# A graph kernel whose token mixer is spread over nine groups of the first edge gather

## The chip, the cores and the metric

One core of one Trainium2 chip. The metric is the device time of one execution in microseconds; three timed runs of the kernel before are shown, and one profiled execution beside them. The core's engines run side by side, each through its own queue in order: TensorE (PE, with its weight loads as PEld), VectorE (DVE), ScalarE (ACT), GpSimd (POOL) and SyncE (SP).

## The reference, cut to what matters

Two layers over 3125 nodes with 256 features, each a graph step, a mixer and an expert network, with LayerNorms between. The change lies in layer 0, before its expert network:

```
xn = layernorm(x)
neigh = segment_sum(edge_weight * xn[src], dst)
y = leaky(xn @ W1.T + b1 + (neigh + neigh * xn) @ W2.T + b2, 0.2);  gnn = y / |y|
h = relu(batchnorm(conv(logmap0(xn))))
s = pointwise(depthwise(h));  q, k, v = split(scaled [h, s], 3);  q, k = relu(q), relu(k)
out = (v k) q / (sum(v) + eps)
mix = expmap0(w_res(logmap0(expmap0(out))) + b_res)
x = x + gnn + mix
```

There are 50000 edges, ordered by `dst`. With a sequence of one position the mixer's attention is a product inside blocks of 32 channels. logmap0, expmap0 and proj scale a row by a function of its length, so every row of the mixer needs the sum of squares of its 1536 features (here **the total**) and of its 512 outputs.

## The kernel before, in words

Nodes lie in T = 25 tiles of 128. Edges are cut into GR = 98 **groups** of 512, gathered from the last to the first. For group `g` POOL issues C = 4 indirect DMAs of 128 rows each into one of B = 4 buffers (`read_rows`); DVE writes four one-hot tiles of 128x80 (`window0`); ACT scales them by the edge weights (`weigh`); PE multiplies rows by one-hots (`gather_pe`, 8 float32 products and 4 bfloat16 ones) into PSUM bank 5 or 6 in turn; DVE adds the window of 80 nodes to the sums `ACC` (`add_window`). A gather waits until the add of two groups before is done.

The whole of layer 0 before the expert network is one program by **steps**, the same `for g in range(STEPS0)` in the PE, ACT and DVE blocks: step g holds group g and whatever tables of step numbers put beside it. No scheduler moves anything: each engine runs its own list in order, and semaphores hold it where a result of another is needed. Beside the groups stand:

- steps 0 to 8: the rows scaled for the convolution (`scaled_tile`, three tiles a step), then the batch norm's sums.
- the **mixer of a tile**, from step 12 on, in quarters that `MSTEP` spreads evenly: `mixer_conv` and `mixer_relu` (ACT, which also squares the result); `mixer_second` (six products of the depthwise and pointwise weights, L1197, and the first two block sums, L1200), which ACT copies out of PSUM at once; in the next quarter `mixer_sums` (the other block sums L1207, and the total L1210) beside DVE's `mixer_products` (two multiplications, L1627 and L1628, and the reduction L1629 of 12x128 squares to 128); then `mixer_divide` (bound L1635, sum L1638, reciprocal L1639, two multiplications L1641 and L1642), beside ACT's `mixer_eps` (L903); in the last quarter `mixer_out` (the residual weights L1215, the lengths L1219, for which ACT squares the quotient in L910), which ACT copies out (L912).
- the **node part** of a tile (`node_input`, `node_rows` L1233 and L1235, `node_output` L1655 and L1656), at step N0.
- six **parts** of 5, 5, 5, 5, 4 and 1 tiles, in which DVE and ACT take roots and scale, add and normalise the rows of all their tiles (`part_norms` to `part_sums`, L1662 to L1728), in ten consecutive steps, and PE transposes them (`turn_part_row` L1250).

In the DVE's list a step runs `window0(g + 1)`, then mixer, node and part work, and `add_window(g)` at its end. In ACT's list `weigh(g + 1)` comes first. Two steps' one-hots have room. Three lines to follow a wait by:

```
pe.wait_ge(S("mix_sq"), o + 1)    # in mixer_sums: waits for DVE's reduction of the same step
v.wait_ge(S("mix_sums"), o + 1)   # in mixer_divide: waits for that total
pe.wait_ge(S("mix_osq"), o + 1)   # in mixer_out: waits for ACT's squares of the same step
```

## Time and profile before

| | |
|---|---|
| timed runs | 2015.89, 2008.18, 2014.52 us, median 2014.52 us |
| profiled execution, its own time | 2014.03 us |
| its span | 2012.0 us |
| mean granted TensorE clock | 0.846 |
| busy over the span | PE 79%, PEld 72%, DVE 49%, ACT 32%, POOL 48% |

A row of the profile names engine, line of the kernel, operation, and what is written from what is read; DVE and ACT rows give partitions x elements. PE's float32 products appear as two records each. Busy time of PE is modelled and overlaps by a little from one row to the next, so a stretch is best read from start to start. The granted clock is 1.00 where PE runs at 2.4 GHz and 0.50 where it runs at 1.2 GHz. Idle time is given with the line that ended it.

### The profile page before, as it was taken

The numbers are of one execution on the slowest core, as the hardware profiler recorded it, in microseconds if no ns is written. First come the engines' busy times: TensorE is split into PE (matmuls) and PEld (weight loads), VectorE is DVE, ScalarE is ACT, GpSimd is POOL, SyncE is SP. The second block draws the span as 40 slices with busy tenths as digits, with TensorE's granted clock in tenths as the row PEclk, the third lists the DMA queues.
The fourth block names the chain that finished last, engine by engine and source line by source line (L and its number), as shares of the span: only waits on it lengthen the run. The fifth ranks groups of instructions, "written<-read, shape, count | busy, mean of one in ns | idle before, by whom it ended". The sixth has DMA issues, their size and how long they took to land. (4 is left out here: it accounts for less than half of the span.)

```text
span 2012.0 us, 29368 instructions
## 1 busy us (share of the span) xinstructions
PE 1584.3 (79%) x10110; PEld 1455.1 (72%) x10110; DVE 985.4 (49%) x2778; ACT 645.5 (32%) x1860; POOL 973.6 (48%) x970
## 2 busy tenths in 40 slices
PE   2988886877867867289975999989899855999970
PEld 1988876866866767267754898989888844999960
DVE  7336555665565656522335556633323237333337
ACT  3334353443444443324334121112112110333322
POOL 4645553553544533160003766677777733555522
PEclk9988886877878878589996677799899967999985
DMA  6322221221222211010004323334344355222223
GB/s 206 90 71 74 77 77 47 69 78 43 77 63 65 80 53 53 6 48 0 0 0 153 105 81 88 90 110 119 105 119 119 107 211 163 69 69 72 69 100 140
DMA packets 87206, 169.35 MB, mean 84 GB/s; under 512 B 20304, under 2 KB 49275, under 8 KB 87070
## 3 DMA queue, kind: packets, MB, share of 16 engines
q0 software_dynamic: 43776, 119.60, 20.5%
q1 hardware_dynamic: 42945, 47.39, 7.2%
q8 instruction: 79, 1.29, 0.3%
q10 hardware_dynamic: 348, 0.60, 0.1%
q14 instruction: 58, 0.47, 0.1%
HBM read 145.82 MB, written 21.70 MB: 83 GB/s over the span
## 5 line engine op out<-in xcount | busy, mean ns | idle before, releaser
L417 POOL DMA_INDIRECT work<-xn_table,tables x392 | 378.1, 965 | 396.4 <-PE PS L434 271.0
L417 POOL DMA_INDIRECT work<-xs_table,tables x392 | 380.9, 972 | 332.2 <-issue 300.0
L430 PE MATMUL PS<-work 128*128 128x80 f32 x3136 | 444.5, 304 | 39.1 <-DVE work L1890 18.4
L430 PEld LDWEIGHTS PS<-work 128*128 128x128 f32 x3136 | 433.8, 220 | 48.7 <-issue 21.0
L443 DVE TENSOR_TENSOR big<-big,PS 128x240 f32 (+1 forms) x196 | 71.0, 362 | 352.2 <-PE PS L430 183.4
L873 ACT ACTIVATE work<-work,tables 128x80 f32<-128x80 bf16 x392 | 108.9, 355 | 174.7 <-DVE work L1732 174.5
L1037 ACT ACTIVATE work<-PS,work 128x128 f32<-128x128 f32 x200 | 56.3, 372 | 221.6 <-PE PS L1355 221.5
L1455 PEld LDWEIGHTS PS<-tables,work 128*128 128x128 f32 x1024 | 122.0, 196 | 2.7 <-issue 1.1
L1082 ACT ACTIVATE work<-PS,f0r 128x128 f32<-128x128 f32 x256 | 73.2, 369 | 156.2 <-PE PS L1455 156.2
L1455 PE MATMUL PS<-tables,work 128*128 128x128 f32 x1024 | 122.3, 279 | 0.7 <-DVE work L2112 0.7
L1467 PE MATMUL PS<-work 128*128 x512 | 119.4, 379 | 0.0
L1355 PE MATMUL PS<-work 128*128 128x128 f32 x800 | 109.3, 302 | 1.7 <-DVE work L1900 1.7
L1355 PEld LDWEIGHTS PS<-work 128*128 128x128 f32 x800 | 107.3, 218 | 2.6 <-DVE work L1900 1.9
L1215 PE MATMUL PS<-work 128*128 128x256 f32 x200 | 67.6, 497 | 51.6 <-DVE work L1642 51.6
L1467 PEld LDWEIGHTS PS<-work 128*128 128x128 f32 x512 | 92.3, 190 | 14.2
L819 POOL DMA_INDIRECT expert_rows<-tables,zeros x64 | 63.2, 987 | 72.6 <-DVE tables L2123 63.0
L1373 PE MATMUL PS<-work 128*128 128x256 f32 x400 | 94.8, 382 | 1.7 <-ACT work L1037 1.7
L813 POOL DMA_INDIRECT work<-token_rows,zeros x64 | 62.8, 981 | 61.0 <-PE PS L1445 47.4
L1215 PEld LDWEIGHTS PS<-work 128*128 128x128 f32 x200 | 46.9, 246 | 61.9 <-DVE work L1642 54.1
L1307 PE MATMUL PS<-work 128*128 128x256 f32 x400 | 87.6, 380 | 3.5 <-ACT work L576 3.5
L567 PE MATMUL PS<-big,work 128*128 x320 | 89.1, 440 | 0.0
L1307 PEld LDWEIGHTS PS<-work 128*128 128x128 f32 x400 | 75.6, 190 | 16.1 <-issue 6.0
(420 smaller groups left out, 2750.2 us busy)
## 6 DMA issues: line engine op xcount, KB each, us to landing
big<-in_f_w SPq DMA_DIRECT2D x1, 8192.0 KB, 25.7
work<-in_f_w SPq DMA_DIRECT2D x1, 8192.0 KB, 35.2
work<-expert_rows SPq DMA_DIRECT2D x5, 1280.0 KB, 10.9
work<-xn_table,tables POOLq DMA_INDIRECT x392, 2.8
work<-xs_table,tables POOLq DMA_INDIRECT x392, 2.8
xn_table<-MB SPq DMA_DIRECT2D x5, 640.0 KB, 3.3
xs_table<-MB SPq DMA_DIRECT2D x5, 640.0 KB, 3.3
token_rows<-MB SPq DMA_DIRECT2D x5, 640.0 KB
```

The source lines that it names most:

```text
L417: nc.gpsimd.indirect_dma_start(out=gath[:, g % B, j, :], out_offset=None, in_=dram, in_offset=bass.IndirectOffsetOnAxis(ap=idx[:, GR - 1 - ...
L430: ins = nc.tensor.matmul(PS[:, 5 + g % 2, k * W:(k + 1) * W], gath[:, g % B, j, k * P:(k + 1) * P], oh[:, g % 2, j, :], start=j == 0, stop ...
L443: nc.vector.tensor_tensor(into, into, v3(PS[:, 5 + g % 2, 0:planes * W], W), ALU.add).then_inc(S("added"), 1)
L567: ins = nc.tensor.matmul(PS[:, 4 + n % 4, 0:HALF], w[k], rhs(k, c * CH + h * HALF), start=k == 0, stop=k == KD - 1)
L873: ins = nc.scalar.activation(oh[:, g % 2, j, :], oh16[:, g % 2, j, :], ACT.Copy, scale=ewt[:, GR - 1 - g, j:j + 1])
L1082: ins = nc.scalar.activation(ht[:, n % 2, m, :], PS[:, 2 + n % 2, m * P:(m + 1) * P], ACT.Relu, bias=b1s[:, n % 2, m:m + 1])
L1215: nc.tensor.matmul(PS[:, 2, 0:D], oo[:, j, :], wres[:, j, :], start=j == 0, stop=j == 3)
L1307: ins = nc.tensor.matmul(slot(u), f0h[:, e, k, u * P:(u + 1) * P], f0w2[:, e, k, :], start=(e, k) == (0, 0), stop=(e, k) == (TOPK - 1, 3))
L1355: ins = nc.tensor.matmul(up_slot(m), g1w1[:, k, m * P:(m + 1) * P], agg[:, o % 3, k, :], start=k == 0, stop=k == KD - 1)
L1373: ins = nc.tensor.matmul(down_slot(event), g1h[:, o % 2, m, :], g1w2[:, m, :], start=m == 0, stop=m == 7)
L1455: ins = nc.tensor.matmul(PS[:, 2 + n % 2, m * P:(m + 1) * P], w1s[:, n % 2, j, m * P:(m + 1) * P], xt[:, n % 2, j, :], start=j == 0, stop= ...
L1467: ins = nc.tensor.matmul(PS[:, 6 + n % 2, 0:D], ht[:, n % 2, m, :], e_w2[:, ds(e, 1), m, :].rearrange("p a f -> p (a f)"), start=False, st ...
```

## The change

Every piece of the mixer gets a table of its own, counted from the step SECOND of the tile's second product: convolution at -2, relu at -1, second product 0, ACT's copies +1, DVE's products +2, block sums +3, total and divide +4, ACT's squares of the quotient +5, the residual product +6. Tiles follow each other by 3 or 4 steps, so the pieces of up to three tiles stand in one step. The total and the residual product are no longer written to banks 3 and 2 but to the free columns of the gather's own bank, ahead of the group's products, and `sum` of the group releases them; DVE, not ACT, copies the residual rows (`mixer_rows`). Four additions take the place of the reduction. The quotient is written to `rr`, not over `oo`. `add_window(g)` moves to the front of DVE's step, `window0` and `weigh` run two groups ahead over a ring of three, and `weigh` moves behind ACT's mixer copies. The parts' pieces stand one or two steps apart instead of in consecutive steps; rows are scaled four tiles a step instead of three; the second layer's gather keeps its ring of two. The diff, cut to its core:

```diff
-SCALED = 3
+SCALED = 4
 FACTORS = -(-T // SCALED)
-MIX0 = FACTORS + 3
-MSTEP = [MIX0 + k * (GR - 1 - MIX0) // (4 * T - 1) for k in range(4 * T)]
-N0 = [max(DONE[o], MSTEP[4 * o + 3]) + 1 for o in range(T)]
+SECOND0, SECOND1 = FACTORS + 4, GR - 7
+SECOND = [SECOND0 + o * (SECOND1 - SECOND0) // (T - 1) for o in range(T)]
+CONV = [b - 2 for b in SECOND]
+RELU = [b - 1 for b in SECOND]
+SQUARE = SECOND
+EVICT = [b + 1 for b in SECOND]
+PRODUCTS = [b + 2 for b in SECOND]
+BLOCKS = [b + 3 for b in SECOND]
+TOTAL = [b + 4 for b in SECOND]
+DIVIDE = TOTAL
+LENGTH = [b + 5 for b in SECOND]
+MIXED = [b + 6 for b in SECOND]
+N0 = [max(DONE[o] + 1, SECOND[o] + 2) for o in range(T)]
 PARTS = ((0, 5), (5, 10), (10, 15), (15, 20), (20, 24), (24, 25))
 NPART = len(PARTS)
-PART0 = [N0[hi - 1] + 2 for lo, hi in PARTS]
-TURN0 = {}
+PART0 = [max(N0[hi - 1] + 1, MIXED[hi - 1]) for lo, hi in PARTS]
+TURN0, PARTSUM, step = {}, [], 0
 for p, (lo, hi) in enumerate(PARTS):
-    for o in range(lo, hi):
-        TURN0[o] = PART0[p] + 6 + (o - lo) // 2
-YRING = 10
-STEPS0 = PART0[-1] + 10
+    step = max(step, PART0[p] + 12)
+    for o in range(lo, hi, 2):
+        while step in N0 or step - 1 in N0:
+            step += 1
+        TURN0.update({a: step for a in range(o, min(o + 2, hi))})
+        step += 2
+    PARTSUM.append(TURN0[hi - 1] + 2)
+YRING = 8
+STEPS0 = PARTSUM[-1] + 1
+RINGS = (3, 2)
...
+        def mixed_rows(bank):
+            return bank[:, 3 * W:3 * W + D]
+
+        def mixed_scalars(bank):
+            return bank[:, 3 * W + D:3 * W + D + 2]
 
...
-            def mixer_out(o):
-                t = tile_at(o)
+            def mixer_length(o):
                 act.wait_ge(S("mix_o"), o + 1)
                 if o > 0:
-                    act.wait_ge(S("mix_ft"), o)
-                nc.scalar.activation(osq_, oo_, ACT.Square).then_inc(S("mix_osq"), 1)
-                act.wait_ge(S("mix_ft"), o + 1)
-                nc.scalar.activation(MB[:, t, :], PS[:, 2, 0:D], ACT.Copy)
-                nc.scalar.activation(sc[:, 0:2, t], PS[:, 2, D:D + 2], ACT.Copy).then_inc(S("mix_read"), 1)
+                    act.wait_ge(S("sum"), MIXED[o - 1] + 1)
+                nc.scalar.activation(osq_, rr_, ACT.Square).then_inc(S("mix_osq"), 1)
...
+                for o in range(T):
+                    if EVICT[o] == g:
+                        mixer_evict(o)
+                    if SQUARE[o] == g:
+                        mixer_square(o)
+                    if RELU[o] == g:
+                        mixer_relu(o)
+                    if TURN0[o] + 1 == g:
+                        copy_part_row(o)
...
-                        copy_part_row(o)
+                    if DIVIDE[o] == g:
+                        mixer_eps(o)
+                if g + 2 < GR:
+                    weigh(g + 2)
+                for o in range(T):
+                    if LENGTH[o] == g:
+                        mixer_length(o)
...
-                    pe.wait_ge(S("mix_read"), o)
+                    pe.wait_ge(S("mix_qv"), o)
+                for j in range(KQ):
+                    ins = nc.tensor.matmul(PS[:, 2 + j // 4, (j % 4) * P:(j % 4 + 1) * P], bd[:, j, :],
+                                           hh[:, o % 2, 2 + j, :], start=True, stop=True)
+                ins.then_inc(S("mix_s"), 1)
+
+            def mixer_blocks(o):
+                pe.wait_ge(S("mix_qv"), o + 1)
+                if o > 0:
                     pe.wait_ge(S("mix_o"), o)
-                for j in range(KQ):
-                    nc.tensor.matmul(PS[:, 2 + j // 4, (j % 4) * P:(j % 4 + 1) * P], bd[:, j, :],
-                                     hh[:, o % 2, 2 + j, :], start=True, stop=True)
                 for j in range(2):
-                    ins = nc.tensor.matmul(PS[:, 4, j * P:(j + 1) * P], blockones[:, :], hh[:, o % 2, 4 + j, :],
+                    nc.tensor.matmul(PS[:, 4, j * P:(j + 1) * P], blockones[:, :], hh[:, o % 2, 4 + j, :],
+                                     start=True, stop=True)
+                for j in range(2):
+                    ins = nc.tensor.matmul(PS[:, 4, (2 + j) * P:(3 + j) * P], blockones[:, :], ks[:, j, :],
                                            start=True, stop=True)
-                ins.then_inc(S("mix_s"), 1)
-
-            def mixer_sums(o):
-                pe.wait_ge(S("mix_qv"), o + 1)
-                for j in range(2):
-                    nc.tensor.matmul(PS[:, 4, (2 + j) * P:(3 + j) * P], blockones[:, :], ks[:, j, :],
-                                     start=True, stop=True)
+                ins.then_inc(S("mix_blk"), 1)
+
+            def mixer_total(o, bank):
                 pe.wait_ge(S("mix_sq"), o + 1)
-                nc.tensor.matmul(PS[:, 3, D:D + P], ones[:, :], sqsum, start=True, stop=True).then_inc(S("mix_sums"), 1)
-
-            def mixer_out(o):
+                nc.tensor.matmul(bank[:, 3 * P:4 * P], ones[:, :], sqsum, start=True, stop=True)
+
+            def mixer_out(o, bank):
                 pe.wait_ge(S("mix_o"), o + 1)
                 for j in range(4):
-                    nc.tensor.matmul(PS[:, 2, 0:D], oo[:, j, :], wres[:, j, :], start=j == 0, stop=j == 3)
-                nc.tensor.matmul(PS[:, 2, D + 1:D + 2], ff[:, 0, :], ident[:, 0:1], start=True, stop=True)
+                    nc.tensor.matmul(mixed_rows(bank), rr[:, j, :], wres[:, j, :], start=j == 0, stop=j == 3)
+                nc.tensor.matmul(mixed_scalars(bank)[:, 1:2], ff[:, 0, :], ident[:, 0:1], start=True, stop=True)
                 pe.wait_ge(S("mix_osq"), o + 1)
                 for j in range(4):
-                    ins = nc.tensor.matmul(PS[:, 2, D:D + 1], osq[:, j, :], ones[:, 0:1], start=j == 0, stop=j == 3)
-                ins.then_inc(S("mix_ft"), 1)
+                    nc.tensor.matmul(mixed_scalars(bank)[:, 0:1], osq[:, j, :], ones[:, 0:1], start=j == 0, stop=j == 3)
...
+                if 2 <= g < GR:
+                    pe.wait_ge(S("added"), g - 1)
+                for o in range(T):
+                    if TOTAL[o] == g:
+                        mixer_total(o, PS[:, 5 + g % 2, :])
+                    if MIXED[o] == g:
+                        mixer_out(o, PS[:, 5 + g % 2, :])
                 if g < GR:
                     gather_pe(pe, 0, g)
...
+                    if BLOCKS[o] == g:
+                        mixer_blocks(o)
+                    if SECOND[o] == g:
+                        mixer_second(o)
+                    if CONV[o] == g:
+                        mixer_conv(o)
...
-                if o > 0:
-                    v.wait_ge(S("mix_ft"), o)
-                    v.wait_ge(S("mix_sums"), o)
                 nc.vector.tensor_tensor(oo[:, 0:2, :], at[:, 6:8, :], at[:, 2:4, :], ALU.mult)
                 nc.vector.tensor_tensor(oo[:, 2:4, :], at[:, 8:10, :], at[:, 0:2, :], ALU.mult).then_inc(S("mix_r"), 1)
-                nc.vector.tensor_reduce(out=sqsum, in_=sq.rearrange("p j n -> p n j"), axis=AX.X, op=ALU.add)\
-                    .then_inc(S("mix_sq"), 1)
+                ch(nc.vector.tensor_tensor(sq[:, 0:6, :], sq[:, 0:6, :], sq[:, 6:12, :], ALU.add))
+                ch(nc.vector.tensor_tensor(sq[:, 0:3, :], sq[:, 0:3, :], sq[:, 3:6, :], ALU.add))
+                ch(nc.vector.tensor_tensor(sq[:, 0, :], sq[:, 0, :], sq[:, 1, :], ALU.add))
+                nc.vector.tensor_tensor(sqsum, sq[:, 0, :], sq[:, 2, :], ALU.add).then_inc(S("mix_sq"), 1)
+
+            def mixer_bound(o, bank):
+                nc.vector.tensor_scalar(ff[:, 0, :], bank[:, 3 * P:4 * P], 1.0 / A2, 1.0, ALU.mult, ALU.max)\
+                    .then_inc(S("mix_f"), 1)
 
             def mixer_divide(o):
                 at = hh[:, o % 2, :, :]
-                v.wait_ge(S("mix_sums"), o + 1)
-                nc.vector.tensor_scalar(ff[:, 0, :], PS[:, 3, D:D + P], 1.0 / A2, 1.0, ALU.mult, ALU.max)\
-                    .then_inc(S("mix_f"), 1)
                 v.wait_ge(S("mix_eps"), o + 1)
                 ch(nc.vector.tensor_tensor(rr, at[:, 6:10, :], ff[:, 2:3, :].to_broadcast((P, 4, P)), ALU.add))
                 ch(nc.vector.reciprocal(rr, rr))
                 v.wait_ge(S("mix_r"), o + 1)
-                ch(nc.vector.tensor_tensor(oo, rr, oo, ALU.mult))
-                nc.vector.tensor_tensor(oo, oo, PS[:, 4, :].rearrange("p (j n) -> p j n", n=P), ALU.mult)\
+                ch(nc.vector.tensor_tensor(rr, rr, oo, ALU.mult))
+                nc.vector.tensor_tensor(rr, rr, PS[:, 4, :].rearrange("p (j n) -> p j n", n=P), ALU.mult)\
                     .then_inc(S("mix_o"), 1)
+
+            def mixer_rows(o, bank):
+                t = tile_at(o)
+                nc.vector.tensor_copy(MB[:, t, :], mixed_rows(bank))
+                nc.vector.tensor_copy(sc[:, 0:2, t], mixed_scalars(bank)).then_inc(S("mix_read"), 1)
 
...
+            window0(1)
+            for t in range(SCALED):
+                scaled_row(t)
             for g in range(STEPS0):
-                if g + 1 < GR:
-                    window0(g + 1)
+                for o in range(T):
+                    if TOTAL[o] == g:
+                        v.wait_ge(S("sum"), g + 1)
+                        mixer_bound(o, PS[:, 5 + g % 2, :])
+                    if MIXED[o] == g:
+                        v.wait_ge(S("sum"), g + 1)
+                        mixer_rows(o, PS[:, 5 + g % 2, :])
+                if g < GR:
+                    add_window(v, 0, g)
+                if g + 2 < GR:
+                    window0(g + 2)
+                for o in range(T):
+                    if N0[o] - 1 == g:
+                        node_input(o)
...
+                    if DIVIDE[o] == g:
+                        mixer_divide(o)
+                    if PRODUCTS[o] == g:
+                        mixer_products(o)
...
                     if PART0[p] == g:
                         part_norms(p)
-                    if PART0[p] + 1 == g:
+                    if PART0[p] + 2 == g:
                         part_mixed(p)
-                    if PART0[p] + 2 == g:
+                    if PART0[p] + 4 == g:
                         part_lengths(p)
-                    if PART0[p] + 3 == g:
+                    if PART0[p] + 6 == g:
                         part_sum(p)
-                    if PART0[p] + 4 == g:
+                    if PART0[p] + 7 == g:
+                        part_node_sum(p)
+                    if PART0[p] + 8 == g:
                         part_variance(p)
-                    if PART0[p] + 5 == g:
+                    if PART0[p] + 10 == g:
                         part_rows(p)
-                    if PART0[p] + 9 == g:
+                    if PARTSUM[p] == g:
```

PE's list in one stretch, before: from the block sums of a tile to its residual product. `mix_sq` and `mix_o` come from DVE, `oh` from ACT's `weigh`, `added` from `add_window`.

```order
L1207 MATMUL PS<-work,blockones 128x128 [waits mix_qv]
L1207 MATMUL PS<-work,blockones 128x128
L1210 MATMUL PS<-work,ones 128x128 [waits mix_sq]
L1184 MATMUL PS<-MB,work 128x128 [waits mix_h]
L1184 MATMUL PS<-MB,work 128x128 x11
L430 MATMUL PS<-work 128x80 [waits added,rows1,oh]
L430 MATMUL PS<-work 128x80 x7
L434 MATMUL PS<-work,ones 128x80 x4
L430 MATMUL PS<-work 128x80 [waits added,rows2,oh]
L430 MATMUL PS<-work 128x80 x7
L434 MATMUL PS<-work,ones 128x80 x4
L1215 MATMUL PS<-work 128x256 [waits mix_o]
```

PE's list in the change: from the lengths of tile 0 (L1244) over a group (L448, L452), the block sums of tile 1 and the second product of tile 2 (L1217) to the total of tile 1 (L1235) and the next group.

```order
L1244 MATMUL PS<-ones,work 128x1 [waits mix_osq]
L1244 MATMUL PS<-ones,work 128x1 x3
L448 MATMUL PS<-work 128x80 [waits added,rows1,oh]
L448 MATMUL PS<-work 128x80 x7
L452 MATMUL PS<-work,ones 128x80 x4
L1226 MATMUL PS<-work,blockones 128x128 [waits mix_o,mix_qv]
L1226 MATMUL PS<-work,blockones 128x128
L1229 MATMUL PS<-work,blockones 128x128 x2
L1217 MATMUL PS<-work 128x128 [waits mix_qv,mix_h]
L1217 MATMUL PS<-work 128x128 x5
L1235 MATMUL PS<-work,ones 128x128 [waits mix_sq,added]
L448 MATMUL PS<-work 128x80 [waits added,rows2,oh]
```

The total stands one group or more behind the products it reads, and the next tile's products lie between; before, it stood right behind its own tile's second quarter.

DVE's list before: products and reduction, the node output of a tile, the add and one-hots of a group, and the bound of the same tile.

```order
L1627 TENSOR_TENSOR work<-work 128x256 [waits mix_sums,mix_ft,mix_qv]
L1628 TENSOR_TENSOR work<-work 128x256
L1629 TENSOR_REDUCE work<-work 128x128
L1655 TENSOR_TENSOR work<-PS,work 128x256 [waits n0_mm]
L1656 SCALAR_TENSOR_TENSOR work<-work 128x256 [waits dve]
L441 TENSOR_LOAD base [waits sum]
L441 ISA x2
L443 ISA
L443 TENSOR_TENSOR big<-big,PS 128x3x80
L1732 TENSOR_SCALAR work<-iota,tables 128x80 [waits added]
L1732 TENSOR_SCALAR work<-iota,tables 128x80 x3
L1635 TENSOR_SCALAR work<-PS 128x128 [waits mix_sums]
```

DVE's list in the change: the bound of a tile (L1654), the group's add (L461), the one-hots of two groups on (L1761), a node input, and the divide.

```order
L1654 TENSOR_SCALAR work<-PS 128x128 [waits sum]
L459 TENSOR_LOAD base [waits sum]
L459 ISA x2
L461 ISA
L461 TENSOR_TENSOR big<-big,PS 128x3x80
L1761 TENSOR_SCALAR work<-iota,tables 128x80 [waits added]
L1761 TENSOR_SCALAR work<-iota,tables 128x80 x3
L1676 SCALAR_TENSOR_TENSOR work<-big 128x256 [waits n0_mm]
L1660 TENSOR_TENSOR work<-work 128x512 [waits mix_eps]
L1661 RECIPROCAL work<-work 128x512 [waits dve]
L1663 TENSOR_TENSOR work<-work 128x512 [waits mix_r,dve]
L1664 TENSOR_TENSOR work<-work,PS 128x512 [waits dve]
```

The bound now waits for `sum`, the end of the group's products, and the add of the group no longer stands behind the mixer's work of its step.

ACT's list in the change, in the step ahead of a tile's second product: the relu of one tile (L906), which waits for the divide of the tile two before (`mix_o`), then the weighing of a group (L897), then the squares of that quotient (L935).

```order
L906 ACTIVATE work<-PS,work 128x128 [waits mix_o,mix_conv]
L906 ACTIVATE work<-PS,work 128x128 x5
L897 ACTIVATE work<-work,tables 128x80 [waits oh16]
L897 ACTIVATE work<-work,tables 128x80 x3
L935 ACTIVATE work<-work 128x512 [waits sum,mix_o]
```

Before, the relu ran in the step of the divide and the squares stood behind the weighing of a later step.

## Rows read from the trace of the kernel before

**Rows 1.** Windows: start:end, length, busy of PE, PEld, DVE, ACT, POOL (count), clock, DMA.
```profile
154.00:805.00 651.00, 501.15 (x3436) 475.94 (x3436) 393.16 (x848) 270.30 (x828) 313.53 (x324) 0.83 0.23 66
...
57.00:842.00 785.00, 605.28 (x4136) 571.08 (x4134) 448.88 (x1018) 317.52 (x969) 365.14 (x380) 0.83 0.22 64
```

**Rows 2.** Waits of 150 to 800 us: who waited, for whom, us in total, times, longest.
```profile
POOL work L417 <- PE PS L434: 245.9, 51, 13.5
...
PE PS L1215 <- DVE work L1642: 47.9, 18, 5.6
...
PE PS L1219 <- ACT work L910: 40.9, 14, 9.2
...
PE PS L1210 <- DVE work L1629: 30.6, 21, 2.7
```

**Rows 3.** Timeline of PE: the total (L1210) of four tiles, start and duration.
```profile
149.01 0.65 PE L1210 MATMUL PS<-work,ones 128*128 128x128 f32 x2 [2.72 <-DVE work L1629]
...
292.01 0.49 PE L1210 MATMUL PS<-work,ones 128*128 128x128 f32 x2 [1.10 <-DVE work L1629]
...
329.06 0.79 PE L1210 MATMUL PS<-work,ones 128*128 128x128 f32 x2 [2.72 <-DVE work L1629]
...
799.97 0.49 PE L1210 MATMUL PS<-work,ones 128*128 128x128 f32 x2 [1.07 <-DVE work L1629]
```

**Rows 4.** Timeline of PE at full clock: start and duration of each kind of product.
```profile
434.69 2.84 PE L1184 MATMUL PS<-MB,work 128*128 128x128 f32 x24
...
488.60 1.91 PE L430 MATMUL PS<-work 128*128 128x80 f32 x16
...
490.49 1.58 PE L1197 MATMUL PS<-work 128*128 128x128 f32 x12
491.91 0.61 PE L1200 MATMUL PS<-work,blockones 128*128 128x128 f32 x4
492.35 1.03 PE L1233 MATMUL PS<-work,big 128*128 128x256 f32 x4
...
511.89 1.99 PE L1215 MATMUL PS<-work 128*128 128x256 f32 x8 [1.08 <-DVE work L1642]
...
514.82 1.05 PE L1219 MATMUL PS<-ones,work 128*128 128x1 f32 x8 [0.82 <-ACT work L910]
```

**Rows 5.** Groups of DVE in 154 to 805 us: count, busy us, mean ns.
```profile
L1639 DVE RECIPROCAL work<-work 128x512 f32<-128x512 f32 x25 | 83.8, 3353 | 0.9
L1732 DVE TENSOR_SCALAR work<-iota,tables 128x80 bf16<-128x80 f32 x332 | 66.4, 272 | 2.1
L1629 DVE TENSOR_REDUCE work<-work 128x128 f32<-128x1536 f32 x24 | 66.1, 2754 | 0.0
L443 DVE TENSOR_TENSOR big<-big,PS 128x240 f32 x83 | 33.5, 404 | 101.0 <-PE PS L434 86.0 <-issue 11.4 <-DVE st L1701 2.3
...
L1642 DVE TENSOR_TENSOR work<-work,PS 128x512 f32<-128x512 f32 x24 | 16.5, 688 | 0.8
...
L1649 DVE SCALAR_TENSOR_TENSOR work<-big 128x256 f32<-128x256 f32 x24 | 10.2, 427 | 0.8
```

**Rows 6.** Groups of ACT in 154 to 805 us: count, busy us, mean ns.
```profile
L873 ACT ACTIVATE work<-work,tables 128x80 f32<-128x80 bf16 x332 | 92.4, 356 | 155.5 <-DVE work L1732 155.2
L882 ACT ACTIVATE work<-PS,work 128x128 f32<-128x128 f32 x144 | 52.7, 459 | 19.7 <-PE PS L1184 19.7
...
L910 ACT ACTIVATE work<-work 128x512 f32<-128x512 f32 x24 | 14.8, 617 | 7.9 <-DVE work L1642 7.9
```

**Rows 7.** Timeline of the first part: five row sums on DVE in one run.
```profile
305.49 2.07 DVE L1691 SCALAR_TENSOR_TENSOR X<-MB,sc,X 128x256 f32<-128x256 f32 x5
```

**Rows 8.** A window of the second layer's gather: PE busy throughout, its clock in the eighth place.
```profile
1174.00:1190.00 16.00, 16.00 (x72) 15.64 (x73) 10.90 (x39) 1.61 (x6) 10.88 (x12) 0.50 0.35 99
```

**Rows 9.** Timeline of PE at the lower clock: the same products as in rows 4.
```profile
421.62 3.68 PE L430 MATMUL PS<-work 128*128 128x80 f32 x16
...
809.20 3.78 PE L1215 MATMUL PS<-work 128*128 128x256 f32 x8 [3.61 <-DVE work L1642]
...
814.76 2.05 PE L1233 MATMUL PS<-work,big 128*128 128x256 f32 x4
```

108 lines of the change are left out of this document (35 added, 73 removed).

## The prediction

> **What bounds the kernel now.** The windows come first. Layer 0 up to its expert network takes the stretch from 57 to 842 us, 785 us of the span of 2012.0, and the mixer fills 154 to 805 us of it [rows 1]. There PE is busy for 501.15 of 651 us and its mean granted clock is 0.83, so it spends about a third of the time at 1.2 GHz; DVE is busy for 393.16 us. Neither is full, so the stretch is set by engines that wait for each other in turn. The waits, read next, say where [rows 2]: PE stands 47.9 us before the residual product L1215 until DVE's divide ends, 40.9 us before the lengths L1219 until ACT has squared the quotient, 30.6 us before the total L1210 until DVE's reduction ends. In all three the user stands right behind its producer in the step program. POOL waits 245.9 us for groups to end, so the gathers' DMAs are not the limit. The totals, one a tile, give the rhythm [rows 3]: 149.01 to 799.97 us are 24 intervals of **27.1 us**. Intervals with a part in them are longer: 292.01 to 329.06 us is 37.1 us. Seven such long ones average 35.1 us, the other seventeen 23.8 us.
>
> **The work of one tile in the change.** There are 80 steps for 24 tiles, 3.33 a tile. On PE at full clock, from start to start or less the overlap [rows 4]: a group 1.89 us (488.60 to 490.49), second product 1.4, two block sums 0.44 and so four 0.9, convolution 2.75, node product 2 x 0.87, residual product and lengths 1.9 + 0.9, total 0.3. Three tiles in ten steps make 49 us, or 16.4 us a tile. On DVE [rows 5]: the divide is 3.35 + 3 x 0.69, with gaps 5.5 us; add and one-hots 0.40 + 4 x 0.2, with a gap 1.3 us a group (a one-hot counts 0.272, but four in a row overlap). The new additions run over 768, 384, 128 and 128 columns. Between 256 columns (0.427) and 512 (0.688) a column costs 1.02 ns, so they are 0.95 + 0.56 + 0.30 + 0.30 = 2.1 us where the reduction took 2.75, and products with them 3.1 us. The copied residual rows add 0.43 + 0.17 = 0.6 us to DVE. So DVE's sum hardly moves: per tile 393.16/24 = 16.4, less 0.65, plus 0.6, with some 1.3 us of gaps about 17.6 us. That is above PE's 16.4: **if nothing waited, DVE would be the bound.**
>
> **What still waits.** I follow the list with these durations from the end of one divide to the end of the next.
> - First comes a common part. `add_window` and `window0` on DVE 1.2 us; `weigh` on ACT 1.1 us [rows 6], and behind it in ACT's queue the squares 0.6 us; PE's lengths 0.9 and the group behind them 1.9; with handoffs 6.0 us. The residual product itself (1.9) is over by then.
> - Then PE has to reach the next total and end that group: block sums, second product, total, group 4.55 us; or 3.1 us where the second product lies behind the total; or 8.2 us in a tile of four steps, which has one group and a node product more.
> - Then DVE: bound 0.3, add and one-hots 1.3, node input 0.4, divide 5.5, together 7.1 to 7.6 us.
>
> The three kinds alternate: 18.2, 16.3 and 21.9 us, mean 18.8. In two of three tiles the relu, six times 0.37 us, stands ahead of `weigh` in ACT's queue and waits for that divide: +0.9 us, mean 0.6. The step from the end of PE's products to DVE's use costs 0.2 more, twice: 0.4. That is **19.8 us a tile**, of which PE works 16.4 and waits three times for about 1 us. The saving against the 27.1 is what remains of the waits for divide, squares and reduction, which no longer add up one after another.
>
> **The sum.**
> - First total: steps 12 to 15 now lie between second product and total. One step less is spent before the mixer (a group, 1.9 us). From 149 us it moves to about 155: **+6**.
> - 24 intervals: 24 x 19.8 = 475 for 651: **-176**.
> - Parts: each has some 13 us of DVE work, in runs like the 2.07 us of five tiles [rows 7], now one run a step. A run behind a divide delays in full (2.4), others sink about half into DVE's 1 to 4 us waits; ACT's squares of the lengths, 6 us ahead of a `weigh`, and two table loads delay by another 3. I take 8 us a part, five parts: **+40**. The bounds are 3 (nearly all absorbed) and 20 us (what the long intervals cost now, 11.3 us x 7 over four parts).
> - Low clock: all the above is at 2.4 GHz. In the lower state a group takes 3.68 for 1.91 us, a node half 2.05 for 1.03 [rows 4, 9], so PE's 16.4 us become 31 and the tile 33, 13 us more. I take 15% of the time there, a tenth of the tiles: 24 x 0.1 x 13 = **+30**. Bounds: none, and today's third of the time, a quarter of the tiles, 74 us.
> - End: today the last tile's residual product starts at 809.20 us, behind the last group, and the last node product behind it at 814.76 [rows 9]; from the last total to the end of the stage at 842 it is 42 us. In the change that residual product runs ahead of the last group, which saves some 11 us of the tail, but divide, squares and group (7.6 + 6 us) now follow the last total in turn, where they took 5.5 us and more. About 41 us: **-1**.
> - Costed at nothing: DVE's taking the copies from ACT (in the sum above); scaling four tiles a step (PE is busy throughout there, and the total of its work is the same); the memory that moved; the second layer. The four DMAs of a group need about 5 us on POOL, 16.7 us a tile: covered by the 245.9 us of its waits, and by little more than 3 us a tile after. That cover is gone if the tile falls under 17 us.
>
> Together -101 us. The profiled execution took 2014.03 us (span 2012.0), 0.5 below the median of 2014.52. So 2014 - 101 = **1913 us**. A measurement of this kernel can tell about 0.5% (10 us) from no change.
>
> **Rivals.**
> 1. *The clock stays as low as now.* For it: no wait of PE vanishes whole, about six of 1 us remain in three tiles. Against it: the low stretches here follow waits of 4 to 6 us, such as the 3.61 us at 809.20 [rows 9], and the 1.08 us wait at 511.89 is followed by products at full speed [rows 4]. Price: 74 instead of 30, 1957 us. Chance 0.20. The Trainium skill, "TensorE: Matmul & The Clock Gate", section "A second HAM failure mode: psum-queue depth-cycling", says that short idle times between groups of matmuls, frequent enough, make the clock swing between its levels; by that rule this rival holds, and the row at 511.89 speaks against it.
> 2. *Slower.* The clock stays low for most of the stage, since a busy PE alone does not bring it back: in the second layer a stretch of 16 us ran at 0.50 although PE was busy all of it [rows 8]. At 13 us a tile, the gain of 101 plus the 30 already counted is used up when 42% of the tiles are low throughout. At 60% it is 187 us: 2014 - 101 - 30 + 187 = 2070 us. Against it: in the first layer the low stretches end sooner, as that with the group at 421.62 us [rows 9], which was over by 434.69 [rows 4]. Chance 0.05.
> 3. *Parts cost as much as now.* ACT's and DVE's queues are longer and `weigh` stands at the end of ACT's step, so each run of part work holds the group two steps on. 20 for 8 us, five times: +60, 1973 us. Chance 0.12.
> 4. *DVE is the bound and waits vanish.* PE runs ahead and the squares come in time. Then 17.6 us a tile with the parts in it: 24 x 17.6 = 422 for 651, -229, +5 at the ends: 1790 us. Against it: the squares stand behind a `weigh` that waits for DVE's add, and a ring of two banks holds PE. Chance 0.08.
> 5. *It does not do what it says:* the same waits under other names, 2014 us. 0.03.
>
> **How the numbers follow.** The forecast with its own bounds (parts 3 to 12, low clock 5 to 20% of the time) is 1885 to 1940 us, chance 0.52. To hold 8 in 10 the range goes from **1850**, into the cases between forecast and rival 4, to **1985**, past rivals 1 and 3. Faster by over 0.5%: 0.52 + 0.20 + 0.12 + 0.08 = 0.92; within: 0.03; slower: 0.05.
>
> **What would show it.** After the change the totals (L1235) lie 22 to 23 us apart in the mean with parts, 20 without; PE's waits before the residual product fall under 30 us, before the total to nearly none, before the lengths they remain, about 1 us each; DVE is busy for over 75% of the stage and keeps its 449 us; the mean clock of the stage is 0.9 or more. It is wrong if the stage's clock stays at 0.83 (rival 1), if the intervals with parts exceed the others by 10 us (rival 3), or if PE waits for `weigh` (L448 for L897) more than 40 us in all, which no term here has.

## The result, and the profile after

The changed kernel took 1916.32 us in the median (1912.62 to 1920.97, 4 runs), the kernel before beside it 2014.32 us: a ratio of 0.952, interval 0.949 to 0.955. The forecast was 1913 us. The profiled execution took 1920.97 us, its span is 1919.2 us with a mean clock of 0.858.

The windows of the changed kernel (columns as in [rows 1]): the whole stretch, the mixer, and what lies behind the last total.

```profile
57.00:741.00 684.00, 575.73 (x4130) 544.83 (x4128) 436.37 (x1135) 304.49 (x916) 386.78 (x379) 0.86 0.26 74
150.00:700.00 550.00, 465.47 (x3352) 443.14 (x3352) 383.10 (x959) 253.87 (x760) 336.77 (x326) 0.86 0.28 79
700.00:745.00 45.00, 19.63 (x99) 15.85 (x98) 25.34 (x74) 18.77 (x54) 0.00 (x0) 0.65 0.01 3
```

The stage ends at 745.8 us, when the expert network's first product starts, and not at 842. That is 96 us earlier and the whole gain, as the two profiled spans differ by 93 us. PE is now busy for 85% of the mixer where it was for 77%; the clock is 0.86 where it was 0.83 [rows 1], so PE still spends (1 - 0.86)/0.5 = 28% of the mixer's time at 1.2 GHz.

The waits of 150 to 700 us (who waited, for whom, us in total, times, longest), to be held against [rows 2]; POOL's L435 is the gather of a group, PE's L1240 the residual product and L1244 the lengths:

```profile
POOL work L435 <- PE PS L452: 123.1, 32, 10.4
...
PE PS L1240 <- DVE work L1664: 38.7, 21, 5.3
...
PE PS L1244 <- ACT work L935: 36.5, 20, 7.2
```

The wait of PE before the total is gone, and none before a group for the scaled one-hots (L448 for L897) has come in its place. The residual product still waits for the divide 38.7 us, and the lengths wait for ACT's squares 36.5 us, nearly once a tile. POOL's waits have halved: the gather is still covered.

The timeline of PE, from the first total (L1235) to the last, with a tile at the start of the stage between them:

```profile
152.62 0.39 PE L1235 MATMUL PS<-work,ones 128*128 128x128 f32 x2
...
229.02 1.97 PE L1240 MATMUL PS<-work 128*128 128x256 f32 x8 [1.47 <-DVE work L1664]
230.82 0.28 PE L1241 MATMUL PS<-ident,work 128*128 128x1 f32 x2
232.75 1.05 PE L1244 MATMUL PS<-ones,work 128*128 128x1 f32 x8 [1.64 <-ACT work L935]
233.66 2.27 PE L448 MATMUL PS<-work 128*128 128x80 f32 x16
235.72 0.47 PE L452 MATMUL PS<-work,ones 128*128 128x80 bf16 x4
235.99 1.20 PE L1226 MATMUL PS<-work,blockones 128*128 128x128 f32 x4
236.99 1.06 PE L1229 MATMUL PS<-work,blockones 128*128 128x128 f32 x4
237.84 1.88 PE L1217 MATMUL PS<-work 128*128 128x128 f32 x12
239.56 0.39 PE L1235 MATMUL PS<-work,ones 128*128 128x128 f32 x2
...
252.70 1.05 PE L1244 MATMUL PS<-ones,work 128*128 128x1 f32 x8 [0.87 <-ACT work L935]
253.61 1.99 PE L448 MATMUL PS<-work 128*128 128x80 f32 x16
...
699.71 0.39 PE L1235 MATMUL PS<-work,ones 128*128 128x128 f32 x2
```

Three things are to be seen. The 24 intervals fill 547.1 us, 22.8 us each, for the 27.1 of [rows 3]. The wait before the lengths is 0.87 us in this stretch, and 1.64 us in the kind of tile in which the relu stands ahead of the scaling in ACT's queue. There are three kinds, as tiles follow each other by 3, 3 and 4 steps, and the relu is ahead in one of them. And behind the two waits of 1.47 and 1.64 us products run at half speed: the block sums take 1.20 and 1.06 us, at full clock 0.69 and 0.61, and at 239.56 the speed is back. The windows of the same stretch (clock in the eighth place) show that the speed does not fall at the waits, but some 2.5 us behind them, and that PE is busy all the while:

```profile
233.60:234.80 1.20, 1.20 (x12) 1.20 (x12) 0.00 (x0) 0.26 (x1) 0.15 (x1) 1.00 0.43 123
235.40:238.40 3.00, 3.00 (x18) 3.00 (x18) 1.89 (x8) 0.18 (x1) 1.63 (x2) 0.50 0.09 22
238.80:239.60 0.80, 0.80 (x10) 0.80 (x9) 0.18 (x1) 0.53 (x3) 0.63 (x1) 1.00 0.27 56
```

No part is at work here; this low stretch of 3.4 us, from 235.2 to 238.6 us, belongs to the pattern of the tiles. The pair of waits need not be so long: behind 0.79 and 0.87 us (249.75 and 252.70) the clock was 0.50 from 255.7 to 259.1 us, but behind the like pair at 457.64 and 460.59 us it stayed at 1.00.

With a part in the step the lengths wait longer. The timeline of ACT and PE in the third part:

```profile
498.34 0.44 ACT L945 ACTIVATE work<-MB 128x256 f32<-128x256 f32 x1
...
503.97 1.10 ACT L897 ACTIVATE work<-work,tables 128x80 f32<-128x80 bf16 x4
504.97 0.61 ACT L935 ACTIVATE work<-work 128x512 f32<-128x512 f32 x1
...
505.64 1.86 PE L1244 MATMUL PS<-ones,work 128*128 128x1 f32 x8 [7.24 <-ACT work L935]
507.37 3.68 PE L448 MATMUL PS<-work 128*128 128x80 f32 x16
```

Ten squares of row lengths (L945, L947, 6 us) and the scaling of a group stand ahead of the squares that PE waits for; the wait is 7.24 us, and the group behind it takes 3.68 us, where at full clock it takes 1.91 [rows 4].

### The profile page after: what moved, and what is told of

Same layout as the page of the kernel before. It is cut to its first block and busy times, and to the rows that moved or that the text cites. A ratio compares the mean times of both kernels' runs of the same rounds, so it can differ in the third digit from the quotient of the medians.

```text
span 1919.2 us, 29521 instructions
## 1 busy us (share of the span) xinstructions
PE 1559.3 (81%) x10110; PEld 1431.9 (75%) x10110; DVE 975.5 (51%) x2903; ACT 634.8 (33%) x1810; POOL 996.1 (52%) x970
## 5 line engine op out<-in xcount | busy, mean ns | idle before, releaser
L435 POOL DMA_INDIRECT work<-xs_table,tables x392 | 381.4, 973 | 333.2 <-issue 299.5
L435 POOL DMA_INDIRECT work<-xn_table,tables x392 | 400.2, 1021 | 284.6 <-PE PS L452 153.3
L448 PE MATMUL PS<-work 128*128 128x80 f32 x3136 | 445.6, 304 | 36.0 <-DVE work L1928 17.4
L448 PEld LDWEIGHTS PS<-work 128*128 128x128 f32 x3136 | 434.4, 220 | 45.2 <-issue 20.0
L461 DVE TENSOR_TENSOR big<-big,PS 128x240 f32 (+1 forms) x196 | 71.1, 363 | 295.6 <-PE PS L448 186.5
L897 ACT ACTIVATE work<-work,tables 128x80 f32<-128x80 bf16 x392 | 109.1, 351 | 225.7 <-DVE work L1761 225.6
L1377 PEld LDWEIGHTS PS<-work 128*128 128x128 f32 x800 | 109.0, 222 | 2.7 <-DVE work L1938 1.9
L1489 PEld LDWEIGHTS PS<-work 128*128 128x128 f32 x512 | 92.3, 190 | 14.2
L1395 PE MATMUL PS<-work 128*128 128x256 f32 x400 | 94.8, 382 | 1.7 <-ACT work L1058 1.7
L1240 PE MATMUL PS<-work 128*128 128x256 f32 x200 | 57.1, 435 | 44.1 <-DVE work L1664 44.1
L1329 PE MATMUL PS<-work 128*128 128x256 f32 x400 | 87.6, 380 | 3.5 <-ACT work L600 3.5
L1329 PEld LDWEIGHTS PS<-work 128*128 128x128 f32 x400 | 75.6, 190 | 16.1 <-issue 6.0
L1661 DVE RECIPROCAL work<-work 128x512 f32<-128x512 f32 x25 | 83.8, 3353 | 0.9
```

Source lines behind the costliest of these rows:

```text
L435: nc.gpsimd.indirect_dma_start(out=gath[:, g % B, j, :], out_offset=None, in_=dram, in_offset=bass.IndirectOffsetOnAxis(ap=idx[:, GR - 1 - ...
L448: ins = nc.tensor.matmul(PS[:, 5 + g % 2, k * W:(k + 1) * W], gath[:, g % B, j, k * P:(k + 1) * P], oh[:, g % RINGS[layer], j, :], start=j ...
L461: nc.vector.tensor_tensor(into, into, v3(PS[:, 5 + g % 2, 0:planes * W], W), ALU.add).then_inc(S("added"), 1)
L897: ins = nc.scalar.activation(oh[:, g % RINGS[0], j, :], oh16[:, g % RINGS[0], j, :], ACT.Copy, scale=ewt[:, GR - 1 - g, j:j + 1])
L1329: ins = nc.tensor.matmul(slot(u), f0h[:, e, k, u * P:(u + 1) * P], f0w2[:, e, k, :], start=(e, k) == (0, 0), stop=(e, k) == (TOPK - 1, 3))
L1377: ins = nc.tensor.matmul(up_slot(m), g1w1[:, k, m * P:(m + 1) * P], agg[:, o % 3, k, :], start=k == 0, stop=k == KD - 1)
```

## The experiments

Four at a time ran on one chip beside the kernel before, so the ratio to it is what counts. Differences in us are differences of ratios times 2009 us, against the changed kernel's own ratio, 0.952, which came out again beside three of them. A ratio is known to about 0.003, so a difference of two to some 9 us.

> The changed kernel itself, as a measure for the kernels beside it: ratio to the kernel before 0.952, that is some 1911 us where the kernel before takes 2007. All theories: within 5 us of that, granted clock of 150 to 700 us 0.84 to 0.88.

Measured: 1914.47 us (1908.9 to 1915.84), ratio 0.9518.

**Squares of the quotient first in ACT's step.** `mixer_length` moves from the end of the step to its front:

```
                 if g == FACTORS + 2:
                     root_of(fn, bnu)
                     act.wait_ge(S("bn_set"), 1)
+                for o in range(T):
+                    if LENGTH[o] == g:
+                        mixer_length(o)
                 for o in range(T):
                     if EVICT[o] == g:
...
                     weigh(g + 2)
-                for o in range(T):
-                    if LENGTH[o] == g:
-                        mixer_length(o)
```

> ACT squares the quotient first in its step, ahead of the next tile's relu and of the weighing. Theory A (the loop runs through ACT's queue): PE's wait before the lengths, 0.9 us and 1.6 us with a relu ahead, goes away, 1 to 2 us a tile: 1916 - 33 = 1883 us (1865 to 1895). Theory B (PE's own work and its clock set the stage, short waits are not on the path): within 8 us of 1916.

Measured: 1883.54 us (1882.93 to 1889.23), ratio 0.939, 26 us less than the change, as theory A has it. The wait before the lengths is gone. From total to total a tile takes 17.31, 15.95 or 20.69 us by kind, where the changed kernel's take 20.73, 16.99 and 21.68 at best. The first kind gives 3.4 us for a wait of 1.64; the low stretch shown above went with it (3.4 us at half speed, so some 1.7 us). But a new wait came, in the list of waits of PE:

```profile
PE PS L1240 <- DVE work L1664: 41.8, 19, 5.4
PE PS L1257 <- ACT big L961: 21.5, 3, 8.0
PE PS L1257 <- issue: 11.7, 3, 4.0
```

and the timeline of this kernel shows its cause:

```profile
482.95 0.41 PE L1274 MATMUL PS<-ident,MB 128*128 128x128 f32 x2
...
491.55 0.69 DVE L1664 TENSOR_TENSOR work<-work,PS 128x512 f32<-128x512 f32 x1
492.28 0.63 ACT L935 ACTIVATE work<-work 128x512 f32<-128x512 f32 x1 [4.59 <-DVE work L1664]
...
492.81 0.37 ACT L961 ACTIVATE big<-PS 128x256 f32<-128x256 f32 x1
...
493.28 2.05 PE L1257 MATMUL PS<-work,big 128*128 128x256 f32 x4 [8.02 <-ACT big L961]
```

PE had transposed the rows of the part at 483 us; ACT's copy L961, for which the node product waits, stood behind squares that waited for the divide.

**And the copies of transposed rows ahead of them.**

```
+                for o in range(T):
+                    if TURN0[o] + 1 == g:
+                        copy_part_row(o)
                 for o in range(T):
                     if LENGTH[o] == g:
                         mixer_length(o)
...
                         mixer_relu(o)
-                    if TURN0[o] + 1 == g:
-                        copy_part_row(o)
```

> The squares of the quotient first in ScalarE's step, as in the earlier run (1884 us), and ahead of them the two copies of transposed rows. There the squares, waiting for the divide, held these copies back, and PE stood before the node product L1257 for 21.5 us in 3 waits on a copy that it did not have before in this place, and 11.7 us in 3 more behind them. Theory A (a copy queued behind a waiting square holds PE, and the clock falls after such a wait): the three waits of 7 to 8 us go, 22 to 34 us less and some low clock with them; expected 1862 us, range 1850 to 1875. Rival B (these waits only stood ahead of the residual product's, which grows in their place, as that waits for the divide anyway): 1880 to 1888 us, as in the earlier run.

Measured: 1856.27 us (1853.82 to 1857.85), ratio 0.924, interval 0.921 to 0.927: 57 us less than the change, 31 less than with the squares alone. Theory A holds: the L961 wait is 2.8 us in 2, and the residual product's grew by 3 us only (44.9 in 22). This version beats both kernels, the change by 3% and the kernel before by 7.6%. Its timeline of PE behind a wait before the residual product like the one at 229.02 above:

```profile
217.90 1.97 PE L1241 MATMUL PS<-work 128*128 128x256 f32 x8 [1.48 <-DVE work L1665]
...
219.84 1.03 PE L1245 MATMUL PS<-ones,work 128*128 128x1 f32 x8
220.73 1.99 PE L448 MATMUL PS<-work 128*128 128x80 f32 x16
...
222.70 0.69 PE L1227 MATMUL PS<-work,blockones 128*128 128x128 f32 x4
...
225.01 0.39 PE L1236 MATMUL PS<-work,ones 128*128 128x128 f32 x2
```

One wait of 1.48 us, without a second before the lengths, leaves the products at full speed: from group to total 4.28 us, where it was 5.90. It is no single case. In this trace 15 waits before the residual product, of 0.79 to 1.66 us, have no second behind them, and the clock stays at 1.00 from each of them to the next wait; in the changed kernel each of the first six tiles, in its second profile each of the first four, has the pair and a low stretch behind it. Between the first total and the last, PE's waits sum to 55.1 us here and to 84.5 in the changed kernel, and the time at 1.2 GHz is 79 us for 150.

**More work for PE.** In the changed kernel the residual product is computed twice:

```
-                for j in range(4):
-                    nc.tensor.matmul(mixed_rows(bank), rr[:, j, :], wres[:, j, :], start=j == 0, stop=j == 3)
+                for _ in range(2):
+                    for j in range(4):
+                        nc.tensor.matmul(mixed_rows(bank), rr[:, j, :], wres[:, j, :], start=j == 0, stop=j == 3)
```

> The four residual products are computed twice: 1.8 us of work at 2.4 GHz more for PE a tile, right where it waits 0.9 to 1.6 us for ACT's squares. Theory A: the wait swallows half and more of it, 0.2 to 0.9 us a tile are left, 1916 + 12 = 1928 us (1920 to 1940), clock about the same. Theory B (PE is the bound): all of it counts, 45 us and more, 1961 us. Theory C (the short waits before the lengths are what keeps the clock down): the stage's clock rises from 0.86 to over 0.92 and the time stays or falls under 1916.

Measured: 1894.72 us (1891.88 to 1896.13), ratio 0.9432: 17 us *less* with 1.8 us more of PE a tile. Neither A nor B, but C: the clock of 150 to 670 us is 0.94, in the changed kernel 0.88. The doubled product covers the wait before the lengths (of that wait 9.8 us in 5 are left), so the second of the pair of waits is gone, and the first kind of tile takes 19.1 us with its 1.8 us of extra work, for 20.7 without. To tell whether work raises the clock as such or only where it fills a wait, the same was done in the kernel with the copies first, where no such wait is left, and in the changed kernel at a place without one:

```
-                for j in range(KQ):
-                    ins = nc.tensor.matmul(PS[:, 2 + j // 4, (j % 4) * P:(j % 4 + 1) * P], bd[:, j, :],
+                for _ in range(2):
+                    for j in range(KQ):
+                        ins = nc.tensor.matmul(PS[:, 2 + j // 4, (j % 4) * P:(j % 4 + 1) * P], bd[:, j, :],
...
```

> As the run beside it (squares first, copies ahead of them), and the residual product is computed twice, 1.8 us more PE work a tile, 43 us in all at full clock. In the changed kernel that made the time 16 us shorter. Theory C (it filled the short wait before the lengths, and what made the time shorter was that wait's going and the clock with it): with the squares first there is no such wait left to fill; the second copy costs 20 to 43 us against the run beside it, 1882 to 1905 us. Rival D (more PE work raises the granted clock wherever it stands): the clock of 150 to 670 us rises above 0.93 again and the time is within 8 us of the run beside it, or under it.

> The changed kernel with the second product (12 matmuls, 1.5 us at full clock) computed twice; it stands behind a group, and no wait of PE stands right behind or ahead of it. Theory C (extra PE work pays only where it fills a wait): 24 x 1.5 = 36 us more, of which what is not on the path between divides is hidden: in one kind of three the second product lies on that path, in the others it delays the total too; expected 1935 us, range 1925 to 1950, clock of 150 to 700 us 0.84 to 0.89. Rival D (PE work raises the clock wherever it stands): clock 0.92 or more and 1890 to 1915 us.

Measured: 1871.45 us (1869.11 to 1873.43), ratio 0.931, 15 us more than the kernel with the copies first; and 1939.95 us (1935.22 to 1942.87), ratio 0.9653, 27 us more than the change. The windows of 150 to 670 us, of the change (in its second profile), of the second product twice, of the copies first, and of the copies first with the residual product twice (clock in the eighth place):

```profile
150.00:670.00 520.00, 440.59 (x3245) 419.75 (x3243) 369.57 (x923) 246.20 (x739) 322.64 (x315) 0.88 0.28 80
```

```profile
150.00:670.00 520.00, 455.05 (x3354) 436.24 (x3353) 349.56 (x867) 237.69 (x708) 306.08 (x298) 0.88 0.26 76
```

```profile
150.00:670.00 520.00, 449.59 (x3450) 426.09 (x3448) 403.99 (x1014) 265.80 (x800) 335.10 (x327) 0.91 0.29 84
```

```profile
150.00:670.00 520.00, 463.21 (x3594) 437.40 (x3591) 392.31 (x977) 259.95 (x786) 332.20 (x326) 0.96 0.29 84
```

The second product twice is as theory C has it: clock unchanged, time up. The other is between the theories: tiles without a part take 1.7 us more each (19.04, 17.73, 22.39 us for 17.31, 15.96, 20.69), as C has it, and these tiles were at full clock before, but tiles with a part lose little or gain (one of 27.2 us takes 23.1), as the clock rose to 0.96, which D has. So more work paid in tiles with a wait or a low stretch near, and cost nearly its full length elsewhere; 15 us lies outside both forecasts.

**One-hots behind the divide.** In the kernel with the copies first:

```
-                if g + 2 < GR:
+                if g + 2 < GR and g not in DIVIDE:
                     window0(g + 2)
...
                     if DIVIDE[o] == g:
                         mixer_divide(o)
+                        if g + 2 < GR:
+                            window0(g + 2)
```

> The best kernel so far (squares of the quotient first in ScalarE's step, the two copies ahead of them, ratio 0.924) with one edit more: in a tile's step with the divide, VectorE builds the four one-hots (0.8 us) behind the divide, not ahead of it. Theory A (the chain divide, squares, lengths, group, total, divide still sets the tile, and what VectorE does ahead of the divide is on it): 0.8 us less the part that hid ScalarE's answer, 0.3 to 0.8 us a tile, 7 to 19 us, expected 12 us less: ratio 0.918, range 0.913 to 0.922. Rival E (the scaling of the one-hots and the group two steps on now come later, so PE waits before a group, L448 for ScalarE, instead): ratio 0.923 or more, and that wait 10 us or more.

Measured: 1879.07 us (1875.62 to 1884.64), ratio 0.934, 21 us *more*. Tiles without a part are 0.2 to 0.4 us shorter (17.08, 15.62, 20.32), as A has it, but A is wrong on the whole. Rival E is right in the time and wrong in the wait: PE's wait before a group is 3.8 us. The timeline shows what it is:

```profile
323.58 0.63 PE L1275 MATMUL PS<-ident,MB 128*128 128x128 f32 x4
...
330.74 0.85 DVE L1762 TENSOR_SCALAR work<-iota,tables 128x80 bf16<-128x80 f32 x4
331.63 1.12 ACT L897 ACTIVATE work<-work,tables 128x80 f32<-128x80 bf16 x4 [6.87 <-DVE work L1762]
...
332.65 0.63 ACT L961 ACTIVATE big<-PS 128x256 f32<-128x256 f32 x2
...
333.38 2.05 PE L1258 MATMUL PS<-work,big 128*128 128x256 f32 x4 [4.61 <-issue]
```

Once more the copies of transposed rows stand behind an entry of ACT that waits for the divide, this time the scaling of the one-hots. PE's waits before the node product sum to 37.4 us in 6; the profile puts them down to "issue", but this one ends 0.1 us behind the copy. That the copies are the cause is read from this timeline; no run moved them out of the way here.

**Parts of the change undone.** Add of the window and one-hots back at the end of DVE's step from step 12 on, and, which the expectation does not name, the node input in every step:

```
-                if g < GR:
+                if g < 12:
                     add_window(v, 0, g)
...
                         part_sums(p)
+                if 12 <= g < GR:
+                    add_window(v, 0, g)
+                    if g + 2 < GR:
+                        window0(g + 2)
+                for o in range(T):
+                    if N0[o] - 1 == g:
+                        node_input(o)
```

> The changed kernel with one part of it undone: from the twelfth step on, VectorE's add of the window and the one-hots stand at the end of its step again, behind divide, products and the part's work, as in the kernel before. Theory A (what stands between one divide and the next sets the tile): the add and the one-hots no longer lie ahead of the divide, 1.2 us less there, but PE's next group needs both, so each group behind a divide or products waits for them: the divide ends, then add, one-hots, the scaling on ScalarE (2.3 us) come before the group two steps on, and products of 3.1 us delay them in another step; 1 to 2 us a tile more in all, expected +35 us against the changed kernel, ratio 0.970, range 0.955 to 0.985. Rival (VectorE's order does not matter, since it is busy for 70% only): ratio 0.952 within 0.003.

Measured: 2042.85 us (2038.91 to 2048.27), ratio 1.0143: slower than the kernel before, 126 us more than the change where 35 were expected. The waits of PE in 150 to 670 us:

```profile
PE PS L1257 <- DVE work L1676: 53.8, 8, 9.6
PE PS L1257 <- ACT big L961: 35.4, 5, 10.4
PE PS L1244 <- ACT work L935: 21.5, 9, 4.4
PE PS L1240 <- DVE big L461: 14.4, 6, 3.2
```

The node product waits for a node input behind the whole divide, which the expectation had not seen, and the clock falls to 0.81. Without this order in DVE's list the spreading gains nothing. How much of the 126 us is the node input's place and how much that of add and one-hots, this run does not tell, as it moved all three.

DVE's products one step later, so that the total again follows its producer with no group between:

```
-PRODUCTS = [b + 2 for b in SECOND]
+PRODUCTS = [b + 3 for b in SECOND]
```

> DVE's products one step later, so that only a step's border lies between them and the total. Theory A (a group between producer and user is what removes the wait): PE waits some 3 to 4 us before each total, DVE's next step starts later, 1916 + 70 = 1986 us (1960 to 2020). Theory B (PE lags DVE anyway, a neighbouring step is enough): under 1930 us.

Measured: 2025.88 us (2016.68 to 2026.43), ratio 1.0076, 112 us more than the change. The wait is the expected one (PE before the total 75.4 us in 21), but 70 us were expected of it, and part of it only takes the place of the wait before the residual product, which falls to 7.2 us. The clock is lower too, 0.81 in 150 to 700 us for 0.86; how the 112 us divide between waits and clock was not measured. Without the group between producer and user the whole gain is gone.

The parts' pieces close together again (the transposes stay where they were), with the offsets 2, 3, 5, 6 for ACT's 3, 5, 9, 11 and 1, 2, 3, 3, 4, 5 for DVE's 2, 4, 6, 7, 8, 10; of ten such lines one:

```
-                    if PART0[p] + 9 == g:
+                    if PART0[p] + 5 == g:
                         act.wait_ge(S("ln_var"), NI + p + 1)
```

> The parts' pieces in 7 consecutive steps instead of 12. Theory A (a loop through DVE's divide, its add and one-hots, ACT's weighing and squares, PE's lengths and group sets the rhythm, and each run of part work inside it delays it): runs that were hidden one by one now stack, about 7 us more for each of five parts, 1916 + 35 = 1951 us (1930 to 1985). Theory B (the mixer's spreading alone brought the gain, the parts' spreading nothing): within 10 us of 1916.

Measured: 1930.54 us (1921.81 to 1941.66), ratio 0.9601: 17 us more. Half of the expected; spreading the parts is worth some 3 us a part.

The sum of squares as one reduction, and, in a kernel of its own, three tiles scaled a step:

```
-                ch(nc.vector.tensor_tensor(sq[:, 0:6, :], sq[:, 0:6, :], sq[:, 6:12, :], ALU.add))
...
-                nc.vector.tensor_tensor(sqsum, sq[:, 0, :], sq[:, 2, :], ALU.add).then_inc(S("mix_sq"), 1)
+                nc.vector.tensor_reduce(out=sqsum, in_=sq.rearrange("p j n -> p n j"), axis=AX.X, op=ALU.add)\
+                    .then_inc(S("mix_sq"), 1)
```

```
-SCALED = 4
+SCALED = 3
```

> The changed kernel with the sum of the squares as the one reduction again (2.75 us) in place of four additions (0.95 + 0.56 + 0.30 + 0.30 us). VectorE gets 0.65 us more a tile, 16 us in all, behind the products and a step ahead of the total. Theory A (the products' step has slack; PE does not wait before the total): 0 to +6 us, ratio 0.952 to 0.955. Rival (VectorE is close to being the bound, so all it is given shows): +12 to +16 us, ratio 0.958 to 0.960.

> The changed kernel with three tiles scaled a step at the start, not four. The steps up to the first second product rise by two, so the mixer's tiles lie over two steps less, and two groups (1.9 us each) with their share of the start are spent earlier. Theory A (costed at nothing in the prediction, since TensorE is busy throughout there): the first total some 4 us later, the tiles a little closer, the time within 5 us of the changed kernel, ratio 0.950 to 0.955. Rival (the steps given to the mixer are what counts, as fewer steps mean more tiles of three steps and fewer of four, each 4 us apart): the time 5 to 12 us shorter, ratio 0.946 to 0.949.

Measured: 1913.67 us (1911.84 to 1915.2), ratio 0.951, and 1921.62 us (1915.71 to 1925.6), ratio 0.9544. Both as theory A has it: DVE is busy some 22 us more in the stage with the reduction (459.6 us) and the time does not show it, so DVE is not the bound; the 5 us of the other start are within the noise, so it was rightly costed at nothing.

Not undone by itself were the ring of three, the place of the total and the residual product in the gather's bank, and the copy given to DVE; what each is worth is not shown.

## Why the prediction held, and where it did not

- **First total and sum of the intervals: right.** The first total moved by 3.6 us (forecast 6). The intervals sum to 547 us; the forecast's terms give 475 + 40 + 30 = 545. The second profile of the same kernel has 6.9 and 540 us, so much do these figures vary.
- **The tile at full clock: 19.3 us for 19.8.** Kinds two and three show 16.99 and 21.68. The first is 20.73 with its low stretch, which runs 5.90 us from 233.66 to 239.56; the same products take 4.28 us in the kernel with the copies first, so 19.1 us without it. That is 462 us in all for 475. The kinds were forecast at 18.2, 16.3 and 21.9 us, and 1.0 on top; 0.6 of this was for a relu ahead of the scaling in two kinds of three, and it is ahead in one.
- **The low clock: this term was too small.** The forecast took 15% of the time at 1.2 GHz; it is 28%. By its own price (13 us for 33 us at low clock) 28% of 550 us cost 61 us, not 30. The step that failed is the reading of one row: the residual product behind the wait of 1.08 us ran at full speed [rows 4], and this was taken as proof that waits of about 1 us leave the clock alone. But the trace of the kernel before goes on behind these rows, and 3 us after the second wait (0.82 us) it has:

```profile
517.70 2.80 PE L1197 MATMUL PS<-work 128*128 128x128 f32 x12
520.29 1.06 PE L1200 MATMUL PS<-work,blockones 128*128 128x128 f32 x4
```

At full clock these took 1.58 and 0.61 us [rows 4], so this pair of short waits was followed by half speed, as were two more like it there, at 371.95 and 648.52 us; that the low stretches of this kernel follow waits of 4 to 6 us holds for a part of them only. In the changed kernel about 92 of the 150 us at 1.2 GHz between the first total and the last stand at or behind waits of over 2 us, near the 82 us that the forecast's 15% allow; the 58 us beyond stand almost all behind pairs of 0.8 to 1.7 us. In the kernel with the copies first no single wait of this size before the residual product was followed by half speed; in the changed kernel one before a node product was (1.42 us at 593.16), so where the border lies stays open. The forecast "0.9 or more" for the stage missed, with 0.86, and rival 1 was nearer on this point than its price of 1957 us makes it look. The Trainium skill, "TensorE: Matmul & The Clock Gate", section "A second HAM failure mode: psum-queue depth-cycling", has short idle times between groups of matmuls, frequent enough, make the clock swing; by that rule, the timeline at 229 to 240 us agrees, with its waits of 1.47 and 1.64 us.
- **The parts: 24 us for 40, by what is left.** 547 less 462 less 61. This split rests on the price of the low clock and is an estimate; that the sum of both terms is 85 us for 70 (78 in the second profile) goes by the 462 us of the tiles alone. Rival 3, 60 us more for the parts, did not come.
- **The end: +4 us, not -1.** From the last total to the end of the stage it is 46.1 us for 42. The residual product of the last tile starts 9.8 us behind the total, having waited 5.36 us for the divide, and runs at low clock (3.71 us). Behind the stage the profiled execution takes 3 us more than before, where nothing was forecast.
- **What would show it.** Hit: totals 22 to 23 us apart (22.8), no wait before the total, none for the scaled one-hots. Missed: the wait before the residual product (38.7 us, forecast under 30), DVE over 75% busy (383 of 550 us, 70%), tiles without a part at 20 us (the first four intervals, ahead of any part, are 22.34, 18.47, 25.40 and 20.73 us, a low stretch in each), the wait before the lengths (1.8 us each for 1, the parts' long ones in it). DVE kept 436 us of its 449.

So the total came out partly by luck, through two errors that cancel, 15 us too little for parts and clock and 13 us too much for the tile. What was right is the mechanism: the waits no longer add up one after another, and the run that puts the one before the total back loses all of the gain.

## What to carry to other kernels

A user that stands right behind its producer in a step program costs the producer's latency each time; one unit of independent work between them takes it away, if on *every* engine what the pair needs stands ahead of the long operation. When an entry is moved forward in an in-order queue, list what stands behind it: twice here a copy that was long ready sat behind an entry that waited for the divide. Moving it ahead gave 31 us in one case; in the other the kernel was 21 us slower. Where the clock of the matrix engine follows its idle time, a wait costs more than its length (here PE's waits fell by 29 us and the time by 57), and waits are to be judged with their neighbours, not one by one. And when a row is to show that a wait did no harm, read on for some microseconds: here the speed fell up to 3 us behind the wait.

## What was not expected of the hardware

More matrix work made the kernel faster: 43 us of it (24 times 1.8) at the place of a wait took 17 us off the time. The clock went from 0.88 to 0.94. Nor does the speed follow PE's idle time at once: behind the pair of waits it was full until about 235.2 us, some 2.5 us after the second had ended, and then half until 238.6, although PE was busy in all of it. What the chip goes by when it lowers and raises the clock was not measured here and stays open.
